# The order of two score matmuls within a slot of an attention loop

### What does this kernel compute?

```python
x = x + 0.5 * _L0_ffn_ref(_layernorm(x, axis=-1), ...)     # mixture of experts
x = x + _L0_attn_ref(_layernorm(x, axis=-1), ...)          # scan
x = x + 0.5 * _L0_ffn_ref(_layernorm(x, axis=-1), ...)     # mixture of experts
x = x + 0.5 * _L1_ffn_ref(_layernorm(x, axis=-1), ...)     # gated layer
x = x + _L1_attn_ref(_layernorm(x, axis=-1), L1_attn_W_qkv, L1_attn_W_o)
x = x + 0.5 * _L1_ffn_ref(_layernorm(x, axis=-1), ...)     # gated layer
...
def _L1_attn_ref(x, W_qkv, W_o):
    qkv = jnp.einsum('bsm,qhdm->qbhsd', x, W_qkv)
    Q, K, V = (qkv[0], qkv[1], qkv[2])
    scores = jnp.einsum('bhqd,bhkd->bhqk', Q, K)
    causal_mask = jnp.triu(jnp.ones((S, S), dtype=bool), k=1)
    scores = jnp.where(causal_mask, NEG_INF, scores) * (1.0 / np.sqrt(dk))
    ctx = jnp.einsum('bhqk,bhkd->bhqd', softmax(scores), V)
    concat = jnp.transpose(ctx, (0, 2, 1, 3)).reshape(B, S, H * dk)
    return jnp.einsum('bsf,df->bsd', concat, W_o)
```

### What does the change do?

In each slot the query-side unit of step `s + 2` is issued before the key-side unit of step `s`, where it was issued after it. The other work of the slot stays ahead of both, and the streams of the other engines are not edited.

```diff
                                 if g == 1 and b > 0 and u == 0:
                                     turn_cn(b - 1)
-                                unit_scoret(s, u)
                                 if s + 2 < STEPS:
                                     unit_score(s + 2, u)
+                                unit_scoret(s, u)
                         weigh(STEPS - 1, (0, 1, 2, 3))
```

### What does the profiler show before the change?

One profiled execution on the slowest core, in us unless ns is written; L12 is line 12 of the kernel. 1 busy time (PEld: TensorE's weight loads), 2 busy tenths in 40 slices (PEclk: granted clock), 3 DMA queues, 4 the chain that ended last, 5 costly groups with the idle time before them and its releaser, 6 DMA issues. The chain is left out here.

```text
span 1182.1 us, 20492 instructions
## 1 busy us (share of the span) xinstructions
PE 981.8 (83%) x6636; PEld 733.8 (62%) x6636; DVE 685.5 (58%) x1514; ACT 716.5 (61%) x1294; POOL 447.9 (38%) x950
## 2 busy tenths in 40 slices
PE   4469999992777762899999736899999999999998
PEld 4369999981334441899999723455555555555556
DVE  7954333332789858343333247776777666767626
ACT  2257777752678860777777453466657566565675
POOL 0057777772133210777777601131331313121012
PEclk9999999995889965799999958999999999999999
DMA  9312211123011000112212242535253342424202
GB/s 294 109 37 53 52 53 52 52 51 98 20 28 54 18 28 1 48 50 52 53 53 52 47 143 92 145 99 151 68 148 100 104 120 81 133 80 139 66 18 72
DMA packets 83095, 92.02 MB, mean 78 GB/s; under 512 B 20336, under 2 KB 53744, under 8 KB 82928
## 3 DMA queue, kind: packets, MB, share of 16 engines
q1 hardware_dynamic: 71928, 68.39, 19.7%
q0 software_dynamic: 9984, 20.47, 6.8%
q10 hardware_dynamic: 1080, 1.87, 0.5%
HBM read 61.05 MB, written 30.67 MB: 78 GB/s over the span
## 5 line engine op out<-in xcount | busy, mean ns | idle before, releaser
L1612 ACT ACTIVATE a_PT<-a_scoret 128x512 f32<-128x512 f32 x320 | 185.5, 602 | 154.8 <-PE a_scoret L1796 117.5
L596 DVE TENSOR_TENSOR m_H<-m_up,m_G 128x512 f32<-128x512 f32 x156 | 107.9, 691 | 204.3 <-PE m_up L702 140.9
L577 POOL DMA_INDIRECT m_XB<-xs_scratch,m_TOKEN x156 | 152.1, 975 | 156.7 <-POOLq L340 109.8
L1398 DVE TENSOR_REDUCE a_RAW<-a_score 128x4 f32<-128x1024 f32 x128 | 154.9, 1215 | 95.1 <-PE a_score L1786 63.1
L565 POOL DMA_INDIRECT ys_scratch<-m_Y,m_PLACE x156 | 154.7, 992 | 53.7 <-issue 45.4
L1796 PE MATMUL a_scoret<-a_QPAD,a_K 128*128 128x512 f32 x320 | 150.7, 472 | 4.5 <-ACT a_PT L1612 2.7
L1783 PE MATMUL a_score<-a_KPAD,a_Q 128*128 128x512 f32 x320 | 147.2, 466 | 8.1 <-DMA a_KPAD<-qk_scratch 5.6
L719 PE MATMUL m_yp<-W,m_H 128*128 x1248 | 152.2, 275 | 1.9 <-DVE m_H L596 1.9
L719 PEld LDWEIGHTS m_yp<-W,m_H 128*128 128x128 f32 x1248 | 146.3, 192 | 2.2 <-issue 2.2
L194 POOL TENSOR_TENSOR a_ln_m<-a_ln_ST 128x4 f32<-128x4 f32 x20 | 4.4, 222 | 353.7 <-DVE a_ln_ST L163 353.7
L661 ACT ACTIVATE m_WC<-WHI 128x1024 fp32r x78 | 82.7, 1061 | 33.2 <-PE m_up L702 32.3
(11 more groups left out here) (357 smaller groups left out, 2102.4 us busy)
## 6 DMA issues: line engine op xcount, KB each, us to landing
c_GB<-ys_scratch SPq DMA_DIRECT2D x32, 256.0 KB, 3.4
a_Q<-qk_scratch SPq DMA_DIRECT2D x32, 256.0 KB
a_K<-qk_scratch SPq DMA_DIRECT2D x31, 256.0 KB
qk_scratch<-a_HI SPq DMA_DIRECT2D x28, 256.0 KB, 3.4
a_KPAD<-qk_scratch SPq DMA_DIRECT2D x126, 48.0 KB
a_QPAD<-qk_scratch SPq DMA_DIRECT2D x124, 48.0 KB
WLO<-in_w_dram SPq DMA_DIRECT2D x2, 2048.0 KB, 13.0
qk_scratch<-a_LO SPq DMA_DIRECT2D x14, 256.0 KB, 3.7
```

The lines of the kernel that those rows point to most:

```text
L577: nc.gpsimd.indirect_dma_start(XB[:, i % IN, t, :], None, XS, bass.IndirectOffsetOnAxis(ap=TOKEN[:, at:at + 1], axis=0)).then_inc(rows_in[ ...
L596: nc.vector.tensor_tensor(H[:, i % 2, half, :], up[half][:], G[:, half, :], ALU.mult).then_inc(h_ready, 1)
L1398: nc.vector.tensor_reduce(out.rearrange("p o j -> p (o j)"), read, axis=AX.XY, op=ALU.max).then_inc(max_done, 1)
L1612: nc.scalar.activation(PT[:, s % 2, u, :], scoret[u % 2][:], ACT.Exp, scale=SCALE).then_inc(exp_done, 1)
```

### How long did it take before?

| what | value |
|---|---|
| time, median of 3 runs | 1183.42 us (1182.2 to 1188.17) |
| profiled execution: its time / its span | 1183.95 us / 1182.1 us |
| TensorE matmul busy | 981.8 us, 83% |
| TensorE weight load busy | 733.8 us, 62% |
| ScalarE busy | 716.5 us, 61% |
| VectorE busy | 685.5 us, 58% |
| GpSimd busy | 447.9 us, 38% |

### Did it help?

Change in run time: +1.2%.

| what | before | after |
|---|---|---|
| time, median | 1183.26 us (1182.2 to 1188.17) | 1199.65 us (1197.68 to 1203.33) |
| ratio to before, 95% interval | | 1.0125 (1.0093 to 1.0156) |
| profiled execution: its time / its span | 1183.95 / 1182.1 us | 1197.68 / 1195.9 us |
| TensorE matmul busy | 981.8 us | 981.4 us |

The kernel is slower by 1.25%, about 16 us in the medians and 13.8 us between the two profiled spans. TensorE does the same work in the same busy time, so it waits longer. The stretch of the earlier trace rows shows it, in the same columns (PE, PEld, DVE, ACT, POOL; clock, DMA share, GB/s): busy 36.70 us of 40 where it was 38.70.

The account below looks back on a forecast made before the run. TensorE was taken to bound the attention loop from about 740 us on. Wait changes of +2.8 + 1.2 - 1.2 - 1.3 = +1.5 us, rounded down for overlap, gave 1184.5 us, range 1180 to 1190.

Parts of the forecast that it names:

- the wait for KPAD: TensorE's wait at the first query-side unit, 7 times, 5.0 us; claimed to stay, as demand and maxima both come 0.46 us earlier.
- The waits at fixed slots: TensorE's waits at set slots of the attention loop, claimed to be what the swap moves; changes sum to +1.5 us.
- the wait for the copied values: TensorE's wait on ScalarE's order of exponentials, 6 times; claimed to grow by a masked unit each, about 2.8 us.
- the tile KR: TensorE's wait for KR, hanging on ScalarE's order of exponentials, 5 times; claimed to grow by 0.23 us each, 1.2 us.
- the tile ZL: TensorE's wait for ZL, which follows a maximum on VectorE, 5 times; claimed to shrink by 0.23 us each, 1.2 us.
- the single wait of 1.3 us for the maxima's rows: TensorE's one wait for the maxima's rows, 1.3 us; claimed to go.
- a queue held by the key-side scores: Transfer queue: KPAD up to 0.46 us later, wanted 0.46 us earlier; about 1193 us; slower by over 0.5% had 0.16.

### Why was the prediction wrong?

The kernel was expected at 1184.5 us, no change that can be told from before, in a range up to 1190; it took 1199.65 us.

**What failed.** The forecast said that the wait for KPAD, the loads of a later step's keys, should stay at 5.0 us: the first query-side unit asks 0.46 us earlier, but the maxima that release the queue also end that much earlier. It rose to 14.7 us, and that is the main cause of the slowdown. The maxima did end earlier, but that no longer brought KPAD earlier. When the step's last key-side unit ends, the queue first issues five loads, 2.0 us of issuing, and only then stores the maxima. In the kernel before it mostly had to wait for them, in 22 of 31 rounds; after the change they were mostly ready before the five loads were out, and the wait fell from 16.0 to 5.6 us. What was left of the head start went in the store: it began 0.25 us sooner behind the first of the five loads on average and took 0.20 us longer to land. From that first load to the loads that bring KPAD the queue took 7.66 us where it had taken 7.71. So the round that ends with KPAD runs from the last key-side unit, and the change made that unit 0.46 us later and the first use of KPAD 0.46 us earlier. The round lost room at both ends, and TensorE stood still for the difference.

**What shows it.** With the swap only in slots 1 to 8, the KPAD wait was 5.7 us and the kernel took 1188.45 us, 1.0038 of before. With the swap only in slots 0 and 9, it took 1194.71 us, 1.0074 of before. With the whole swap kept but the KPAD loads issued in the queue's idle time, while the maxima are being stored, the kernel took 1179.75 us; the order of before with those earlier loads took 1176.57 us, so the swap then cost 3.2 us and not 16. The swap in slot 0 alone (the earlier demand) took 1.0058 of before, in slot 9 alone (the later release) 1.0028; how the loss divides between them is not settled within their intervals.

**What was right.** No matmul's cost changed: TensorE was busy 981.4 us against 981.8. The waits at fixed slots came as they were summed: the wait for the copied values grew by 2.7 us (2.8 forecast) and that for the tile KR, which ScalarE writes, by 1.1 (1.2), that for the tile ZL, which VectorE writes, shrank by 1.1 (1.2), and the single wait of 1.3 us for the maxima's rows went. With the swap in slots 1 to 8 only, where these waits stand almost alone, the kernel took 1188.45 us, 0.38% over before; that is more than their net sum, and the rest of it is not traced to a wait.

**The rival.** The forecast named the very mechanism as its strongest way to a slower kernel: a queue held by the key-side scores, 0.9 us in perhaps 10 steps, 1193 us. It had the size of the KPAD part about right (9 us; 9.7 in the trace) but set it against the gains, and gave it a small chance on the assumption that the maxima release the queue. That assumption held in the kernel before, in 22 of 31 rounds, but by a narrow margin that the queue's own waits there show: 16.0 us in those 22 waits, 0.73 us each, while the swap moves the maxima and the key-side units against each other by 0.92 us. That the store would also land later, no row of the kernel before could tell. The sum rested on TensorE's waits alone, and they name the late load but not what made it late.

### What carries over to other kernels?

Swapping two neighbours on a saturated engine moves no work on it, but it moves every release and every demand that hangs on the two, so follow each loop that leaves the engine and comes back, and count what the swap takes from its length at both ends. Before saying that something which ends earlier will release something else earlier, look at what that one itself waits for last, and by how much: here the queue waited 0.73 us for the maxima, the swap moved them by more, and then the serial queue was still issuing when they came. A queue's idle time behind its own store is a place for loads that do not depend on it: moving them there took 8 us off the kernel before.

### What did the runs show of the hardware?

The granted clock of TensorE fell for a few microseconds right behind some of the long KPAD waits. In the kernel after (the stretch and its length; busy us and instructions of PE, PEld, DVE, ACT and POOL; clock, DMA share, GB/s), the stretches follow waits of 2.31 and 3.08 us:

```profile
881.70:885.00 3.30, 3.30 (x13) 2.03 (x17) 2.01 (x9) 0.61 (x2) 2.54 (x13) 0.54 0.79 234
...
1043.90:1047.00 3.10, 3.10 (x13) 1.08 (x17) 1.23 (x1) 1.12 (x2) 2.44 (x14) 0.70 0.15 36
```

Here the engine spent part of the stretch at 1.2 GHz instead of 2.4, after having stood still. The length of the wait alone does not tell when this happens: a wait of 1.85 us in the same kernel was not followed by it, while in the kernel before one of 1.79 us was:

```profile
1033.70:1037.00 3.30, 3.29 (x15) 1.08 (x19) 1.98 (x5) 0.60 (x1) 2.48 (x14) 0.59 0.18 52
```

With the swap in slots 1 to 8 only, and with both kernels that load KPAD early, the clock stood at 1.00 in each 40 us from 760 to 1160 us. A late transfer can thus cost a little more than its wait; how much of the 16 us that was is not separated.
